# Attention outputs turned by a round trip through DRAM, with a new order of the PSUM ring

**Profiler page.** One profiled execution on the slowest core, in us unless ns is written; L12 is line 12 of the kernel. 1 busy time (PEld: TensorE's weight loads), 2 busy tenths in 40 slices (PEclk: granted clock), 3 DMA queues, 4 the chain that ended last, 5 costly groups with the idle time before them and its releaser, 6 DMA issues. The chain is left out here.

```text
span 2131.1 us, 31454 instructions
## 1 busy us (share of the span) xinstructions
PE 1811.3 (85%) x9072; PEld 818.2 (38%) x9072; DVE 1275.6 (60%) x3614; ACT 816.3 (38%) x1022; POOL 459.4 (22%) x837
## 2 busy tenths in 40 slices
PE   6948888888889897999388788888885999999998
PEld 3523333333334454444133333333342444444443
DVE  5678988898844554555789887888369321011101
ACT  2105665565674343110056665666732211111000
POOL 3312222121221212333022122212255420000000
PEclk9968999999999898999589999999987999999999
DMA  8243322321300000223544434434052210000000
GB/s 289 112 90 48 48 40 33 47 47 25 46 3 0 1 0 30 98 89 119 61 61 63 58 38 61 62 43 52 2 156 77 72 35 20 0 20 0 20 0 20
DMA packets 57848, 111.15 MB, mean 52 GB/s; under 512 B 19687, under 2 KB 20727, under 8 KB 57224
## 3 DMA queue, kind: packets, MB, share of 16 engines
q1 hardware_dynamic: 54104, 98.81, 23.4%
q0 software_dynamic: 2048, 9.51, 1.5%
q10 hardware_dynamic: 1584, 1.57, 0.2%
HBM read 77.36 MB, written 32.51 MB: 52 GB/s over the span
## 5 line engine op out<-in xcount | busy, mean ns | idle before, releaser
L748 ACT ACTIVATE att_probs<-banks 128x1024 f32<-128x1024 f32 x576 | 573.5, 1025 | 448.2 <-PE banks L653 447.1
L793 DVE CUSTOM_DVE_ANT_0 banks<-banks,mask_q 128x128 f32<-128x128 f32 (+3 forms) x1024 | 468.6, 525 | 43.0 <-PE banks L642 34.2
L642 PE MATMUL banks<-att_k_stack,att_q_stack 48*128 48x512 f32 (+3 forms) x1536 | 291.9, 420 | 136.6 <-ACT att_probs L748 65.2
L600 POOL TENSOR_SCALAR_AFFINE_SELECT att_probs<-att_probs 128x256 f32<-128x256 f32 x512 | 199.8, 409 | 814.8 <-ACT att_probs L748 807.5
L790 DVE TENSOR_REDUCE att_chunk_max<-banks 128x2 f32<-128x1024 f32 x256 | 311.9, 1224 | 82.1 <-PE banks L642 60.1
L653 PE MATMUL banks<-att_q_stack,att_k_stack 50*128 50x512 f32 (+3 forms) x1536 | 292.9, 424 | 73.5 <-DVE att_chunk_max L793 54.1
L675 PE MATMUL banks<-att_probs,att_v_unit 128*17 128x512 f32 (+3 forms) x3072 | 316.6, 508 | 7.0 <-POOL att_probs L600 3.4
L1404 PE MATMUL banks<-ffn_xT,w_gate_up 128*128 128x512 f32 (+1 forms) x704 | 304.7, 595 | 0.7 <-ACT ffn_xT L225 0.7
L653 PEld LDWEIGHTS banks<-att_q_stack,att_k_stack 50*128 50x128 f32 x1536 | 134.3, 194 | 350.8 <-DVE att_chunk_max L793 174.9
L642 PEld LDWEIGHTS banks<-att_k_stack,att_q_stack 48*128 48x128 f32 x1536 | 149.4, 203 | 225.1 <-ACT att_probs L748 107.6
L1404 PEld LDWEIGHTS banks<-ffn_xT,w_gate_up 128*128 128x128 f32 (+1 forms) x704 | 132.6, 189 | 171.7 <-issue 170.7
(11 more groups left out here) (118 smaller groups left out, 1410.4 us busy)
## 6 DMA issues: line engine op xcount, KB each, us to landing
att_q_stack<-q_parts SPq DMA_DIRECT2D x192, 128.0 KB, 4.8
q_parts<-proj_parts SPq DMA_DIRECT2D x32, 512.0 KB, 2.8
att_k_stack<-k_parts SPq DMA_DIRECT2D x96, 128.0 KB, 6.8
k_parts<-proj_parts SPq DMA_DIRECT2D x20, 512.0 KB, 2.7
att_k_stack<-k_parts SPq DMA_DIRECT2D x96, 64.0 KB, 4.4
gate_up_room<-in_qweight_gu SPq DMA_DIRECT2D x8, 688.0 KB
x<-in_x SPq DMA_DIRECT2D x4, 1024.0 KB, 12.1
out<-x SPq DMA_DIRECT2D x16, 256.0 KB, 2.0
```

The source lines that it names most:

```text
L600: pool.affine_select(out=block, in_=block, compare_op=ALU.is_ge, fill=0.0, base=0, pattern=[[0, 2], [1, P]], channel_multiplier=-1).then_i ...
L642: mm = nc.tensor.matmul(banks[:, e, at:at + b - a], q_stack[slot][rows, p, qt * P:(qt + 1) * P], k_stack[slot][rows, p % KP, a:b], start=T ...
L748: nc.scalar.activation(probs[(c * NS + s) % PROB_SETS][p][:, :, :], ring[(begin + pos) % RING][:, :, :], ACT.Exp, scale=1 / HD ** 0.5).the ...
L793: r = nc.vector.tensor_tensor_reduce(out=banks[:, e, at:at + b - a], in0=banks[:, e, at:at + b - a], in1=k.mask_q[:, 512 - b + a:], scale= ...
```

**Old kernel.**

- median of three runs: 2142.94 us (2134.3 to 2144.56)
- the profiled execution: 2133.0 us; span in the profile 2131.1 us
- mean granted TensorE clock: 0.936 of full speed
- busy, share of the span: PE 85%, PEld 38%, DVE 60%, ACT 38%, POOL 22%
- stretch 300 to 500 us (attention of layer 0), 200 us: PE busy 166.39, DVE 170.25, ACT 123.10, POOL 40.72; clock 0.95, DMA share 0.25
- exponentials (L748), layers 0 and 1 together: first starts at 169.0 us, last at 1538.8 us
- output projection matmuls (L994): first starts at 646.3 us, last at 1627.0 us

**Reference program.**

```python
x = x + _layernorm(attn0(_layernorm(x)))
x = x + _layernorm(ffn0(_layernorm(x)))
x = x + _layernorm(attn1(_layernorm(x)))
x = x + _layernorm(ffn1(_layernorm(x)))
# attn, after the projections and the rotary embedding:
scores = jnp.einsum('bkgqd,bkmd->bkgqm', qg, k) / np.sqrt(HEAD_DIM)
scores = jnp.where(causal, scores, -jnp.inf)
attn = jax.nn.softmax(scores, axis=-1)
out = jnp.einsum('bkgqm,bkmd->bkgqd', attn, v)
out = out.transpose(...).reshape(b, s, HIDDEN)
return out @ Wo
```

**Patch.** The order of the ring becomes query, key, key, query, query, key, key, query; the values matmuls of a slot (a slot is two key entries, i and i + 1) are issued after key entry i + 4; before, they stood behind the query that follows key entry i + 3. The "o" entry is gone. Instead SyncE stores a unit's outputs and sums to DRAM in four transfers, loads the outputs back as rows of 64 partitions into `units` (heads and dimensions on the partitions), loads the sums packed as 128 x 32, VectorE inverts them, SyncE stores the inverse and loads it again broadcast over 64 partitions, and for every pair of units GpSimd multiplies 128 x 1024 elements in place. The stage `output` uses `units` as it stands for the stationary side of its matmuls: its gather, its transposes and its copies are gone, and it ends the path of the last unit first.

```diff
-VALUES_AFTER = 2
+VALUES_AFTER = 4
 HALF_DONE = [max(s for s, segs in enumerate(KEY_SLOTS) if any(a // 512 == h for _, a, _ in segs)) for h in range(2)]
-OUT_AT = 6
-COPY_AT = [2 * HALF_DONE[0] + 2 + VALUES_AFTER, 3]
+INVERT_AT = 12
+PACKED = GH * SEQ // P
+COPY_AT = [2 * HALF_DONE[0] + 2 + VALUES_AFTER, VALUES_AFTER + 1]
...
+def pair_columns(units, pair, rows):
+    return units[rows, bass.ds(2 * pair, 2), :].rearrange("p a n -> p (a n)")[:, 0:SEQ]
+def pair_rows(unit):
+    return slice(unit % 2 * HR, (unit % 2 + 1) * HR)
+def pack_sums(sp, scratch, spread, units, unit, pair, parity, loaded):
+    heads = scratch[3][bass.ds(unit, 1), :, :, :]
+    values = heads[:, :, 0:HD, :].rearrange("a j d t -> (a j) d t")
+    sums = heads[:, :, HD:VW, :].rearrange("a j o (n w) -> (a j) (o n) w", w=PACKED)
+    sp.dma_start(spread[:, SEQ:SEQ + PACKED], sums).then_inc(loaded, 16)
+    sp.dma_start(pair_columns(units, pair, pair_rows(parity)), values).then_inc(loaded, 16)
+def invert_sums(nc, spread, ready):
+    nc.vector.reciprocal(spread[:, SEQ + PACKED:], spread[:, SEQ:SEQ + PACKED]).then_inc(ready, 1)
+def store_inverse(sp, scratch, spread, unit, stored):
+    rows = scratch[4][bass.ds(unit, 1), :, :].rearrange("a j (n w) -> (a j n) w", w=PACKED)
+    sp.dma_start(rows, spread[:, SEQ + PACKED:]).then_inc(stored, 16)
+def spread_inverse(sp, scratch, spread, unit, parity, loaded):
+    rows = scratch[4][bass.ds(unit, 1), :, :].rearrange("a j t -> (a j) t").unsqueeze(1).broadcast_to([GH, HD, SEQ])
+    sp.dma_start(spread[pair_rows(parity), 0:SEQ], rows).then_inc(loaded, 16)
+def scale_out(pool, spread, units, pair, scaled):
+    at = pair_columns(units, pair, slice(0, P))
+    pool.tensor_tensor(at, at, spread[:, 0:SEQ], ALU.mult).then_inc(scaled, 1)
...
-        def entries(v, outputs):
+        def entries(v):
             out = []
             for i in range(NK):
-                out.append(("k", i, 0))
                 ahead = v + 1 + (i + LEAD) // NQ
-                if ahead < UNITS:
-                    out.append(("q", (i + LEAD) % NQ, ahead - v))
-                if outputs and i == OUT_AT:
-                    out.append(("o", 0, -1))
+                pair = [("q", (i + LEAD) % NQ, ahead - v), ("k", i, 0)]
+                out += [e for e in (pair if i % 2 == 0 else pair[::-1]) if e[0] == "k" or ahead < UNITS]
             return out
         HEAD = [("q", i % NQ, i // NQ + 1) for i in range(NQ + LEAD)]
-        NORMAL, FIRST = entries(1, True), entries(0, False)
+        NORMAL = entries(0)
...
+            def store(v):
+                sp.wait_ge(out_copied, 2 * v + 2)
+                for j in range(GH):
+                    sp.dma_start(out_rows[bass.ds(v, 1), j, :, :].rearrange("a r t -> (a r) t"), sums[32 * j:32 * j + VW, :]).then_inc(out_stored, 16)
+            def pack(v, pair, parity):
+                sp.wait_ge(out_stored, 64 * (v + 1))
+                sp.wait_ge(v_staged, 2 * pair + 2)
+                pack_sums(sp, scratch, spread, units, v, pair, parity, sums_loaded)
+            def finish(v, pair, parity):
+                sp.wait_ge(inverse_ready, v + 1)
+                store_inverse(sp, scratch, spread, v, inverse_stored)
+                sp.wait_ge(inverse_stored, 16 * (v + 1))
+                if parity == 0:
+                    sp.wait_ge(spread_free, pair + 1)
+                spread_inverse(sp, scratch, spread, v, parity, inverse_spread)
...
+            with sp.Fori(0, (UNITS - 4) // (2 * SETS)) as six:
+                for i in range(2 * SETS):
+                    load(six * 2 * SETS + SETS + i, i % SETS)
+                    store(six * 2 * SETS + i)
+                    pack(six * 2 * SETS + i, six * SETS + i // 2, i % 2)
+                    shift(six * 2 * SETS + 2 + i, (2 + i) % SETS)
+                    finish(six * 2 * SETS + i, six * SETS + i // 2, i % 2)
...
+            def scale(pair):
+                pool.wait_ge(sums_loaded, 64 * (pair + 1))
+                pool.wait_ge(inverse_spread, 32 * (pair + 1))
+                pool.sem_inc(spread_passed, 1)
+                scale_out(pool, spread, units, pair, spread_free)
...
-            def out_turn(v, banks):
-                pe.wait_ge(out_copied, 2 * v)
-                for qt in range(TPB):
-                    mm = nc.tensor.transpose(banks[:, qt // 4, qt % 4 * P:(qt % 4 + 1) * P], sums[:, qt * P:(qt + 1) * P], k.ident[:, :])
-                mm.then_inc(out_turned, 1)
...
-                    after = order[pos + 1][0] if pos + 1 < len(order) else "k"
-                    step = max(n for kd, n, _ in order[:pos + 1] if kd == "k")
-                    if after == "k":
-                        done = step - 1 - VALUES_AFTER
+                    if kind == "k":
+                        done = i - VALUES_AFTER
                         if done >= 0 and done % PAIRS == 0:
...
-                    act.wait_ge(out_turned, v)
+                    act.wait_ge(out_stored, 64 * v)
...
-            def scale(v, banks):
-                rows = banks[:, :, :].rearrange("p h (n e) -> p (h n) e", e=32)
-                dve.wait_ge(out_turned, v + 1)
-                by = recip[:, :, :].rearrange("p t j -> p (t j)")
-                nc.vector.reciprocal(by, rows[:, :, HD]).then_inc(recip_done, 1)
-                dve.wait_ge(recip_done, v + 1)
-                dst = units[:, bass.ds(v, 1), 0:TPB * HP].rearrange("p a (n d) -> p (a n) d", d=HD)
-                nc.vector.tensor_tensor(dst, rows[:, :, 0:HD], by.unsqueeze(2).broadcast_to([P, GH * TPB, HD]), ALU.mult).then_inc(out_scaled, 1)
+            def invert(v):
+                dve.wait_ge(sums_loaded, 32 * (v + 1))
+                if not first(v):
+                    dve.wait_ge(inverse_stored, 16 * v)
+                invert_sums(nc, spread, inverse_ready)
...
+                    elif i == INVERT_AT and not first(v):
+                        invert(v - 1)
...
+            pack_sums(sp, scratch, spread, units, UNITS - 1, UNITS // 2 - 1, 1, sums_loaded)
+            sp.wait_ge(inverse_ready, 1)
+            store_inverse(sp, scratch, spread, UNITS - 1, inverse_stored)
+            sp.wait_ge(inverse_stored, 16)
+            spread_inverse(sp, scratch, spread, UNITS - 1, 1, inverse_spread)
...
+            def scale_last():
+                pool.wait_ge(sums_loaded, 32)
+                pool.wait_ge(inverse_spread, 16)
+                scale_out(pool, spread, units, UNITS // 2 - 1, last_scaled)
...
-            def gather(c, t):
-                if not first(c):
-                    act.wait_ge(r["turned"], (c - 1) * TPC + t + 1)
-                src = units[:, bass.ds((c // HALVES) * NG, NG), bass.ds(((c % HALVES) * TPC + t) * HP, HP)]
-                nc.scalar.activation(r["rows"][t][:, :].rearrange("p (u n) -> p u n", u=NG), src, ACT.Copy).then_inc(r["made"], 1)
...
+            for n in range(NT):
+                b, tile = divmod(n, TPB)
+                if n == TPB:
+                    pe.wait_ge(last_scaled, 1)
+                tail_free(pe, tail, "normalized", n // TPC, n % TPC)
+                for kt in range(KT):
+                    turned = units[:, 2 * (b * KT + kt):2 * (b * KT + kt) + 2, :].rearrange("p a n -> p (a n)")
+                    mm = nc.tensor.matmul(tail["banks"][n % tail["depth"]][:, :], turned[:, tile * P:(tile + 1) * P], w["o"][:, kt, :],
+                                          start=(kt == 0), stop=(kt == KT - 1))
+                mm.then_inc(tail["y_ready"], 1)
```

More of the change, by code:

```diff
@@ L476, in placed, with attend @@
     return out
-def attend(k, layer, kv_heads, scratch, units):
+def pair_columns(units, pair, rows):
[19 more added lines that the diff above has]
+    pool.tensor_tensor(at, at, spread[:, 0:SEQ], ALU.mult).then_inc(scaled, 1)
+def attend(k, layer, kv_heads, scratch, units, spread):
     nc = k.nc
@@ L483, in attend @@
     KP = max(1, GV // 2)
-    q_parts, k_parts, shift_rows = scratch
+    q_parts, k_parts, shift_rows, out_rows, inverse_rows = scratch
     HP = HD * GH
@@ L572, in _ @@
             shift(1, 1)
[L573 to L576, removed]
-            load(UNITS - 1, (UNITS - 1) % SETS)
-            shift(UNITS - 2, (UNITS - 2) % SETS)
-            shift(UNITS - 1, (UNITS - 1) % SETS)
+            with sp.Fori(0, (UNITS - 4) // (2 * SETS)) as six:
[5 more added lines that the diff above has]
+                    finish(six * 2 * SETS + i, six * SETS + i // 2, i % 2)
+            load(UNITS - 1, (UNITS - 1) % SETS)
+            for v in range(UNITS - 4, UNITS - 1):
+                store(v)
+                pack(v, v // 2, v % 2)
+                if v + 2 < UNITS:
+                    shift(v + 2, (v + 2) % SETS)
+                finish(v, v // 2, v % 2)
+            store(UNITS - 1)
+            sp.wait_ge(out_stored, 64 * UNITS)
+            sp.wait_ge(sums_loaded, 32 * (UNITS - 1))
+            sp.wait_ge(inverse_spread, 16 * (UNITS - 1))
         @block.gpsimd
@@ L601, in mask @@
```

(111 more changed lines are left out.)

8 lines of the change are left out of this document (3 added, 5 removed).

**Predicted.** VectorE's work was taken to nearly set the pace in attention. Ring waits of 3.3 us less 0.9 saved give 2.4 us per unit, 70 us over 29 units; less 15 us in the output stages, 55 us: 2198 us, range 2115 to 2260.

**Outcome.** New time over old: 1.1834, so slower.

The kernel takes 2534.74 us (median of four runs, 2526.11 to 2537.78) against 2142.18 us before: a ratio of 1.1834, with a 95% interval of 1.1791 to 1.1876. The profiled execution has a span of 2534.0 us, and its mean granted TensorE clock is 0.806, where it was 0.936.

The account below looks back on a forecast made before the run.

Parts of the forecast that it names:

- have a whole unit of time and should stay off the path: Attention stages: the new DRAM transfers fit within one unit's time and delay nothing; no time was given for them.
- The order of the ring: Attention stages: every second query entry waits 0.75 us, seven times per unit; net loss 3.3 us per unit before savings.
- the savings of the other part: Removed "o" entry, about 0.9 us per unit or 28 us at most, and output stages, 15 us for both.
- the new waits: VectorE at every second query entry: release, matmuls and handover, 0.75 us each, seven unhidden per unit, 5.3 us.
- the idle time that they replace: VectorE's present idle time ahead of query entries, 4 us per unit, pays for some 2 us of the new waits.
- The savings: VectorE's scaling and handover of the "o" entry, 28 us at most; output stages' transposes and waiting, 15 us for both.
- The side: Whole kernel: chances 0.72 for slower by over 0.5%, 0.08 for within 0.5%, 0.2 for faster by over 0.5%.
- the smaller of two reasons: Attention stages: VectorE's waits from the new ring order, 2.4 us net per unit, 70 us over about 29 units.

**Why the prediction was wrong.**

**The step that failed.** The prediction held that the new transfers "have a whole unit of time and should stay off the path", and gave them no term in the sum. The main cause of the measured outcome is one of them: the store of a unit's outputs and sums, four transfers of 17 rows, ran at the share of one DMA engine in sixteen (0.05 to 0.07), took 13.2 us, and stopped VectorE, ScalarE and SyncE, which wait for it or for what follows it. The changed kernel took 2534.7 us; with the stores alone made as four times 16 rows and once 4 rows it took 2256.1 us. That is 279 of the 393 us (by the ratios to the kernel before on the same chip, 1.183 became 1.057).

**How a wait of one queue stopped all.** The prediction held the sum of the transfers against a unit's time. In the changed kernel SyncE went from a unit's first store to its last stack load in 34.9 us, waits for other engines included, where a unit had taken 30.1 us before. And each wait has a place in the order of an engine: the reciprocal stands ahead of a query entry, the copy of the next outputs ahead of an exponential, the wait for the stores ahead of the shift rows. In the changed kernel VectorE idled 339.7 us ahead of 32 reciprocals, 202.0 us of it inside the attention stages. Moving the reciprocal five entries later left 2465.0 us, with the waits moved to ScalarE and TensorE. So VectorE's wait alone is not the cause; the length of the stores is.

**The clock.** The prediction had no term for it. In the unit looked at closely the granted clock was 0.50 from just before a stop of TensorE of 5.99 us to 20 us behind it, and the mean over layer 0's attention went from 0.96 to 0.70, with the values matmuls at 409.8 instead of 316.6 us in all. How much of the 279 us is the stop and how much the clock was not separated.

**The order of the ring: right in kind and net size, by two errors that cancelled.** It was forecast that every second query entry would wait about 0.75 us for release, matmul and handover, seven times per unit, less 2 us of idle time that it replaces: 3.3 us over 29 units, 96 us, before the savings of the other part. With the new order, and the values matmuls and copies moved with it, but the old path of the outputs, the kernel took 2237.1 us, 103 us more than before; VectorE's idle time ahead of query entries rose by 94 us. The term had two parts, and both were too small: the new waits, forecast at 5.3 us in 29 units or 154 us, came to 192.5 us (0.92 us each instead of 0.75, partly at the lower clock), while the idle time that they replace was forecast at 2 us per unit or 58 us and came to 94.3 us, all that VectorE had waited for these matmuls before. But on the path through DRAM the order was worth 91 us with the slow stores and 19 us, about the size of the intervals, with quick ones, so the term could not simply be added.

**The savings: mis-sized.** Some 28 us were forecast for the scaling and the "o" entry and 15 us for the output stages. With the new order on the old path the kernel took 2237.1 us and with the DRAM path and quick stores on top 2256.1 us; with the old order, that path with quick stores cost 103 us. So the path saved nothing net even with its worst part mended. In the output stages (last exponential to last projection matmul) it took 80.9 and 106.0 us in the changed kernel and 71.4 and 94.7 us with quick stores, against 71.0 and 88.2 us before: the transposes of 9.6 us per layer went, but the last unit's round trip and the wait of the first tail for the last scaling came.

**The side.** Slower was forecast with a chance of 0.72, for the smaller of two reasons, and the time of 2198 us left out the larger; the range ended at 2260 us.

**What stays open.** With quick stores and the old order 103 us of loss remain. The traces show a lower clock there (0.84 for 0.96 in the attention of layer 0) and 34.3 us of VectorE's waits for the sums inside the attention stages; TensorE's wait for the key stacks, 44.3 us, is as before (41.5). A later reciprocal did not lower the loss (2246.0 us), but it made SyncE wait 107.1 us for it, and the stacks came late. Not run were a reciprocal that waits for its 16 KB of sums and not for the 256 KB of outputs, quicker loads (6.4 us from the issue of the second until VectorE saw them), and the ring order without the later values matmuls and copies.

**What to carry to other kernels.**

A round trip through DRAM can be free only if each wait in it stands where its engine has nothing urgent behind it; check the place of every wait in the order of the issuing engine as well as the sum of the transfers. Count the rows of each transfer: here four transfers of 17 rows took three times as long as four of 16 and one of 4, and a DMA share near one sixteenth while someone waits is the sign. Moving a wait can make it longer elsewhere: look at the waits of all engines after the move. In a ring of PSUM buffers with two consumers, an entry that reuses the buffer of the same consumer's previous entry makes that consumer and TensorE take turns.

**What the runs showed of the hardware that was not expected.**

- Stores of 17 x 4 KB rows from SBUF to DRAM, four at a time, moved 272 KB in 13.2 us (20 to 24 GB/s, DMA share 0.05 to 0.07); the same bytes as four transfers of 16 rows and one of 4 rows took 4.4 us, at a share of 0.42.
- The granted clock fell to 0.50 over a microsecond before a stop of TensorE of 6 us, after gaps of 1.36, 0.80 and 0.94 us, and was 0.54 in the 16 us behind the stop, although TensorE was busy for 15.51 of them.
- Reordering entries of the same work cost 103 us on the old path, 91 us on the path through DRAM with slow stores and 19 us with quick ones. The runs do not show why; that longer waits cover the serial one does not fit, as the longest waits stand beside the 91 us.
